# Audio tower on one core: the last batch's moments, rows and choice of experts four steps later in the expert loop

## Chip, core and metric

One core of one Trainium2 chip runs the whole program. The metric is the device time of one execution in microseconds (us), the median of three runs.

## What is computed

The input is x, 4 batches of 750 rows of 64 numbers. Three blocks follow each other:

```python
h = tok(x)                                   # 9-row windows: tanh scores, softmax, weighted sum; 742 rows remain
h = h + attn(layernorm(h))                   # layernorm, q/k/v, relative bias, softmax, projection, layernorm
h = h + ffn(layernorm(h))

# ffn, on every row xf of 64 numbers, E = 8 experts of H = 128:
logits = xf @ gate_w + gate_b
probs = softmax(logits)
top2_vals, top2_idx = top_k(probs, 2)
cw = zeros((N, E)).at[arange(N)[:, None], top2_idx].add(top2_vals)
for e in range(E):
    out += cw[:, e, None] * (gelu(xf @ W1[e] + b1[e]) @ W2[e] + b2[e])
```

All experts are computed for all rows; the two chosen ones have a weight, the rest have zero.

## The kernel before

The 742 rows of a batch are six tiles of 126. The program is one list of instructions for each engine, written out by Python loops, with semaphores between the engines. There is no scheduler: what stands in a list runs in this order.

The attention loop has 24 steps, S0 = 24, one for each tile of each batch. The expert loop follows, with KC = 64 ups: step k is expert k % 8 of half batch k // 8. A half batch is 378 columns, or 364 where the batch ends. Batch b has steps 16b to 16b + 15. In the expert loop

- TensorE does up k (L1397), and at k = 7, 11, 15, ... four downs, k - 7 to k - 4 (L1405). Two downs share a PSUM bank, and there are two such banks: down pair p waits until VectorE has done sum p - 2. At k = 19, 23, 31, ... it transposes results of a half batch (L1415).
- ScalarE applies the gelu (L1067).
- VectorE does gated sum p at k = 7 + 2p (L869): it adds a bias to two experts' results and multiplies by the gates in gb or qk. Two steps behind each transpose of results it adds them to the rows (L884, L886).
- GpSimd adds a sum to the first one of its half batch (L469), for each p that isn't a multiple of 4, one k after the sum. I call these additions p1, p2, p3, p5 and so on.
- SyncE writes batch b's expert weights to memory and loads them back, spread over the partitions, in eight loads (L333, L343), as soon as ScalarE's copy of them (L1040) is there. The gated sums of the batch wait for pairs of these loads. Batch 3's first sum is p = 24.

Between these stand the steps that turn the attention's result into the experts' input, for each batch its own:

1. Moments. VectorE squares and sums (L720, L722, L725); GpSimd takes the power, scales, multiplies by g2b and adds h0 (L454 to L457, "the rows"); VectorE takes statistics (six L731) and seven short steps (L580 to L590) to the variance; GpSimd's second power and product (L460, L461) give the scale.
2. Rows. VectorE writes six tiles of normalized rows (L744), each half of three tiles counted in n3_done. TensorE transposes each half (L1340) and ScalarE copies it out (L1029).
3. Choice. TensorE multiplies by gatew (L1348, the logits); VectorE takes 21 short steps on 126x48 numbers, L773 to L818, each waiting for the one before; ScalarE does a tanh in between (L1036). TensorE transposes the weights (L1353) and ScalarE copies them (L1040).

Where these steps stand is set by tables (L237 to L249). An entry is the k at which a step comes, in order of the steps; x(k) counts in the expert loop. VectorE's table has 37 steps for each batch: 0 to 2 the squares, 3 to 5 the statistics in pairs, 6 to 9 the short steps, 10 to 15 the rows, 16 to 36 the choice. Of two batches in one slot the steps alternate. In VectorE's loop the steps of slot k stand ahead of the gated sum of k:

```python
for k in range(KC + LAG + 3):
    ...
    for b, part in DVE_POST.get(S0 + k, ()):
        post(b, part)
    if LAG <= k < KC + LAG and (k - LAG) % 2 == 0:
        gated((k - LAG) // 2)
```

In TensorE's loop a step of slot k stands between up k and the downs of k, a step of slot k + 0.5 behind the downs. A step on TensorE also waits until the result of the step before it has been copied out of PSUM bank 7.

Of the kernel before, what the change touches and what calls it, by code (L numbers as in the profile page):

```python
# [50 lines left out]
def by_slot(*batches):  # L51

    slots = {}
    for b, parts in enumerate(batches):
        for part, slot in enumerate(parts):
            slots.setdefault(slot, []).append((b, part))
    return slots
# [11 lines left out]
def audio_tower(nc, xrow, xcol, w_qry, w_key, tok_v, tok_b, ln1_g, ln1_b, qkv_w, qkv_b, rtable, scale,  # L69
# [5 lines left out]
    with ExitStack() as ctx:  # L75
# [155 lines left out]
        def x(*slots):  # L231

            return tuple(S0 + n for n in slots)

        PE_POST = by_slot((15, 15.5, 16, 22), (22.5, 23) + x(3, 15.5), x(11, 11.5, 15, 27), x(27.5, 31, 31.5, 43.5))  # L237

        ACT_POST = by_slot((15, 16, 18, 22), (22, 23) + x(3, 16), x(11, 12, 17, 26), x(28, 32, 34, 44))

        DVE_POST = in_turns((10,) * 3 + (12,) * 7 + (14,) * 6 + (17,) * 4 + (18,) * 3 + (19,) * 3 + (20,) * 7 + (21,) * 4,
                            (15,) * 3 + (19,) * 3 + (20,) * 4 + (21,) * 6 + x(0) * 3 + x(2) * 7 + x(4) * 4 + x(6) * 3
                            + x(10) * 2 + x(12) * 2,
                            (22,) * 3 + x(2) * 7 + x(6) * 4 + x(8) * 2 + x(14) * 4 + x(16) * 4 + x(18) * 4 + x(20) * 2
                            + x(22) * 3 + x(24) * 4,
                            x(10) + x(12) * 2 + x(18) + x(20) * 2 + x(22) * 4 + x(26) * 4 + x(28) * 2 + x(34) * 5
                            + x(36) * 4 + x(38) * 4 + x(40) * 4 + x(42) * 4)

        POOL_POST = by_slot((9, 12), (15, 20), (22,) + x(2), x(13, 23))  # L249

        SECOND = {1: "rows", 2: "keys", 3: "queries"}
        HALVES = {6: (0, 1), 7: (2,), 8: (3,), 9: (4, 5), 10: (6,), 11: (7,), 12: (8, 9), 13: (10,), 14: (11,)}
# [122 lines left out]
        def _(pool):  # L375
# [67 lines left out]
            def post(b, part):  # L443

                def wide(t):
                    return t[:, :, :].to_broadcast([P, NT, C])

                def rows(t):
                    return t.unsqueeze(2).to_broadcast([P, NT, C])

                o = ob[:, b % 2, :, :]
                if part == 0:
                    pool.wait_ge(var2, b + 1)
                    link(nc.gpsimd.tensor_tensor(ln2[:, 1, :], ln2[:, 0, :], half_neg[:, 0:NT], ALU.pow))  # L454
                    link(nc.gpsimd.tensor_tensor(o, o, rows(ln2[:, 1, :]), ALU.mult))
                    link(nc.gpsimd.tensor_tensor(o, o, wide(g2b), ALU.mult))
                    nc.gpsimd.tensor_tensor(h1[:, b, :, :], o, h0[:, b, :, :], ALU.add).then_inc(h1_done, 1)  # L457
                else:
                    pool.wait_ge(var3, b + 1)
                    link(nc.gpsimd.tensor_tensor(ln3[:, 5, :], ln3[:, 4, :], half_neg[:, 0:NT], ALU.pow))  # L460
                    nc.gpsimd.tensor_tensor(ln3[:, 6, :], ln3[:, 0, :], ln3[:, 5, :], ALU.mult).then_inc(s3_pow, 1)  # L461
# [10 lines left out]
            for k in range(S0 + KC + LAG + 2):  # L472
                for b, part in POOL_POST.get(k, ()):
                    post(b, part)
# [428 lines left out]
        def _(act):  # L903
# [63 lines left out]
            def half_high(u):  # L967

                b, kind, h = 2 + u // 6, u % 6 // 2, u % 2
                c = slice(HALF * h, HALF * h + HALF)  # L970
                if kind == 2:
                    return
                act.wait_ge(half_mm, u + 1)
                if kind == 0:
                    ins = nc.scalar.activation(hS[:, b - 2, c], ps[:, 7, 0:HALF], ACT.Copy)
                if kind == 1:
                    ins = nc.scalar.activation(kS[:, b, c], ps[:, 7, 0:HALF], ACT.Identity, bias=qkc[:, 1:2])
                ins.then_inc(half_h, 1)
# [40 lines left out]
            def sums_out(g):  # L1019
                act.wait_ge(pv_mm, g + 1)  # L1020
                at_least(act, o_mm, g)
                nc.scalar.activation(oT[:, :], ps[:, 4 if g == NG - 1 else 6, 0:GT * P], ACT.Copy).then_inc(oT_ev, 1)

            def post(b, part):

                if part < 2:
                    h = part
                    act.wait_ge(n3T_mm, 2 * b + h + 1)
                    nc.scalar.activation(nS[:, b, HALF * h:HALF * h + HALF], ps[:, 7, 0:HALF],  # L1029
                                         ACT.Copy).then_inc(nS_ev, 1)  # L1030
                if part == 2:
                    act.wait_ge(lg_shift, b + 1)
                    if b < GELU:
                        nc.scalar.activation(pt[:, 1, :, :], pt[:, 0, :, :], ACT.Exp).then_inc(lg_exp, 1)
                    else:
                        nc.scalar.activation(pt[:, 1, :, :], pt[:, 0, :, :], ACT.Tanh, scale=0.25).then_inc(lg_exp, 1)  # L1036
                if part == 3:
                    act.wait_ge(cwT_mm, b + 1)
                    at_least(act, gate_out, 16 * b)
                    nc.scalar.activation(frow[0:E * NT, 0:P], ps[0:E * NT, 7, 0:P], ACT.Copy).then_inc(cw_h, 1)  # L1040
# [3 lines left out]
            for n in range(B * NT):  # L1044
# [7 lines left out]
                for u in HALVES.get(n, ()):  # L1052
                    half_high(u)
                for b, part in ACT_POST.get(n, ()):
                    post(b, part)
# [3 lines left out]
            for k in range(KC):  # L1059
                if k == 4:  # L1060
                    sums_out(NG - 1)
                for b, part in ACT_POST.get(S0 + k, ()):
                    post(b, part)
# [10 lines left out]
        def _(pe):  # L1074
# [157 lines left out]
            def half_step(u):  # L1232

                b, kind, h = 2 + u // 6, u % 6 // 2, u % 2
                if u == 0:
                    pe.wait_ge(q_out, 2)
                if u > 0:
                    pe.wait_ge(*((half_h, high_copies(u - 1)) if (u - 1) % 6 < 4 else (half_l, low_copies(u - 1))))
                if kind == 0:
                    pe.wait_ge(n1_pool, b)  # L1240
                    for i in range(3):
                        ins = tp(ps[:, 7, P * i:P * i + P],
                                 n1[:, b % 2, 3 * h + i, :, :].rearrange("p d c -> p (d c)"), ident[0:P, 0:P])
                else:
                    rows = slice(C * h, C * h + C)
                    ins = mm(ps[:, 7, 0:HALF], wqk[rows, 2 - kind, :, :].rearrange("p d c -> p (d c)"),  # L1246
                             hS[rows, b - 2, HALF * h:HALF * h + HALF], start=True, stop=True)
                ins.then_inc(half_mm, 1)
# [80 lines left out]
            def post(b, step):  # L1329

                if not last_post:
                    pe.wait_ge(half_l, low_copies(11))
                if last_post:
                    c, s = last_post[-1]
                    pe.wait_ge(*((nS_ev, 2 * c + s + 1), (nS_ev, 2 * c + s + 1), (lg_read, c + 1), (cw_h, c + 1))[s])
                last_post.append((b, step))
                if step < 2:
                    pe.wait_ge(n3_done, 2 * b + step + 1)
                    for i in range(3):
                        ins = tp(ps[:, 7, P * i:P * i + P],  # L1340
                                 n3[b][:, 3 * step + i, :, :].rearrange("p d c -> p (d c)"), ident[0:P, 0:P])
                    ins.then_inc(n3T_mm, 1)
                elif step == 2:
                    pe.wait_ge(nS_ev, 2 * b + 2)
                    if b == 0:
                        pe.wait_ge(ffnw_in, FFNW)
                    for i in range(NT):
                        ins = mm(ps[0:P, 7, E * i:E * i + E], nS[0:C, b, P * i:P * i + P], gatew[0:C, :], start=True,  # L1348
                                 stop=True)
                    ins.then_inc(lg_mm, 1)  # L1350
                else:
                    pe.wait_ge(cw_done, b + 1)
                    tp(ps[0:TALL, 7, 0:P], cws[:, :], ident[0:P, 0:P]).then_inc(cwT_mm, 1)  # L1353
# [5 lines left out]
            for n in range(B * NT):  # L1359
# [14 lines left out]
                for u in HALVES.get(n, ())[-1:]:  # L1374
                    if n % GT:
                        half_step(u)
                for b, step in PE_POST.get(n - 0.5, ()):
                    post(b, step)
# [6 lines left out]
                for u in HALVES.get(n, ())[-1:]:  # L1385
                    if n % GT == 0:
                        half_step(u)
                for b, step in PE_POST.get(n, ()):
                    post(b, step)
# [41 lines left out]
            for k in range(KC + LAG):  # L1431
                if k % (2 * E) == 0 and k < KC:
                    pe.wait_ge(nS_ev, k // E + 2)
                if k < KC:
                    up(k)
                for b, step in PE_POST.get(S0 + k, ()):
                    post(b, step)
# [8 lines left out]
                if k in TURNS:  # L1446
                    y_rows(TURNS.index(k))
                for b, step in PE_POST.get(S0 + k + 0.5, ()):
                    post(b, step)
# [35 lines left out]
```

## Time and profile before

| | |
|---|---|
| median of 3 runs | 186.75 us (186.72 to 187.93) |
| the profiled execution | 187.74 us |
| its span, first to last instruction | 186.0 us |
| TensorE busy | 171.6 us, 92% |
| VectorE busy | 130.1 us, 70% |
| ScalarE busy | 111.7 us, 60% |
| GpSimd busy | 60.7 us, 33% |
| granted TensorE clock | 0.996 of full |

The times of the rows further down count from the start of the span. Each row of a timeline has its start, its duration, engine, line, operation, out<-in and shapes; in brackets is the idle time ahead of it with what ended it. The difference of 1.74 us between the execution and its span lies around the instructions.

### The profile page before, as it was taken

Reading aid. Unit: us, or ns where it says so; the run is one execution under the profiler, and the core shown is the slowest. Engines: PE = TensorE matmul, PEld = TensorE weight load, DVE = VectorE, ACT = ScalarE, POOL = GpSimd, SP = SyncE. Lnnn points to the kernel's source line nnn. Section 1 sums busy time; section 2 is a strip of 40 time slices with the busy share of each in tenths; the row PEclk is TensorE's granted clock in tenths of the full one; section 3 lists DMA queues with packets and bytes.
Section 4 is the critical chain, followed back from the end, with each engine's and each line's share of the span. In section 5 each row is a group of like instructions: output and inputs, shape, how many; then the busy total and the mean of one; then the engine's idle time right before and its main releaser. Section 6 shows DMA issues by size and latency. Waiting matters only on the chain.

```text
span 186.0 us, 3698 instructions
## 1 busy us (share of the span) xinstructions
PE 171.6 (92%) x1252; PEld 97.1 (52%) x1252; DVE 130.1 (70%) x406; ACT 111.7 (60%) x231; POOL 60.7 (33%) x82
## 2 busy tenths in 40 slices
PE   5998899879997999999999898999979899989994
PEld 5654349347874554547455644643624364343443
DVE  4289697768657667565795598189899967963660
ACT  0378659246536779677586857876554546647540
POOL 4000000400700615964308003733673642344320
PEclk9999999999999999999999999999999999999998
DMA  4317139700000000000000000490029187018701
GB/s 111 90 18 159 19 17 214 91 0 4 2 0 4 0 0 4 0 7 0 0 0 4 0 2 4 110 229 1 4 69 239 35 224 156 0 39 231 157 18 23
DMA packets 17299, 10.61 MB, mean 57 GB/s; under 512 B 11650, under 2 KB 16898, under 8 KB 17280
## 3 DMA queue, kind: packets, MB, share of 16 engines
q1 hardware_dynamic: 16672, 10.31, 25.1%
q8 instruction: 10, 0.16, 0.4%
q10 hardware_dynamic: 608, 0.06, 0.2%
q14 instruction: 9, 0.07, 0.1%
HBM read 9.51 MB, written 0.86 MB: 56 GB/s over the span
## 4 chain that ended last, share of the span: by engine, by line
PE 73%; DVE 15%; issue 6%; ACT 4%; POOL 0%; DVEq 0%; POOLq 0%
PE ps L1314 9%; PE ps L1397 9%; PE ps L1286 8%; PE ps L1405 7%; PE ps L1118 5%; PE ps L1300 5%; PE ps L1083 3%; PE ps L1170 3%; PE ps L1348 3%; PE ps L1246 3%; PE ps L1173 2%; PE ps L1229 2%; PE ps L1252 2%; PE ps L1340 2%; PE ps L1324 2%
## 5 line engine op out<-in xcount | busy, mean ns | idle before, releaser
L1067 ACT ACTIVATE ts<-ps,b1s 128x378 f32<-128x378 f32 (+1 forms) x64 | 31.8, 570 | 17.9 <-PE ps L1397 17.9
L690 DVE CUSTOM_DVE_ANT_0 ts<-ps,hankel 126x742 f32<-126x742 f32 x24 | 22.3, 930 | 14.2 <-PE ps L1286 13.4
L1006 ACT ACTIVATE xT<-ts,nmax 126x742 f32<-126x742 f32 x24 | 21.9, 913 | 12.5 <-DVE nmax L690 12.5
L1405 PE MATMUL ps<-ts,w2s 128*64 128x378 f32 (+1 forms) x128 | 24.2, 489 | 1.6 <-DVE kbuf L869 1.3
L400 POOL TENSOR_TENSOR ln<-ln,half_neg 126x6 f32<-126x6 f32 x4 | 5.9, 1479 | 59.0 <-DVE ln L590 59.0
L1397 PE MATMUL ps<-nS,w1s 64*128 64x378 f32 (+1 forms) x128 | 24.5, 497 | 0.0
L1015 ACT ACTIVATE pT<-ps 126x384 f32<-126x384 f32 (+1 forms) x48 | 20.5, 480 | 4.7 <-PE ps L1300 4.3
L1286 PE MATMUL ps<-kS,qk 64*126 64x372 f32 x96 | 22.3, 503 | 0.4 <-DVE qk L651 0.4
L1314 PE MATMUL ps<-pT,vals 126*64 126x378 f32 x96 | 18.6, 496 | 0.5 <-issue 0.3
L1300 PEld LDWEIGHTS ps<-ident,xT 62*126 62x126 f32 (+1 forms) x288 | 12.4, 138 | 10.2 <-issue 8.3
L1300 PE MATMUL ps<-ident,xT 62*126 62x62 f32 (+1 forms) x288 | 15.9, 231 | 1.2 <-ACT pT L1015 1.2
L371 DVE TENSOR_TENSOR ts<-qbuf,kbuf 128x765 f32<-128x765 f32 x18 | 16.0, 951 | 1.0 <-ACT kbuf L920 1.0
L1397 PEld LDWEIGHTS ps<-nS,w1s 64*128 64x128 f32 x128 | 11.4, 185 | 8.1 <-ACT ts L1067 2.3
L469 POOL TENSOR_TENSOR ts<-ts 128x378 f32<-128x378 f32 x12 | 10.8, 900 | 13.9 <-DVE ts L869 13.6
L1405 PEld LDWEIGHTS ps<-ts,w2s 128*64 128x64 f32 x128 | 7.5, 135 | 14.0 <-issue 8.6
L932 ACT ACTIVATE ts<-ts 128x765 f32<-128x765 f32 (+1 forms) x14 | 13.5, 1013 | 1.9 <-DVE ts L371 1.9
L1118 PE MATMUL ps<-ts,v 128*64 128x378 f32 x72 | 12.6, 489 | 0.8 <-ACT ts L932 0.7
L469 POOL TENSOR_TENSOR kbuf<-kbuf 128x364 f32<-128x364 f32 x9 | 7.8, 870 | 12.0 <-DVE kbuf L869 11.9
L460 POOL TENSOR_TENSOR ln<-ln,half_neg 126x6 f32<-126x6 f32 x4 | 5.3, 1331 | 16.2 <-DVE ln L590 16.2
L1314 PEld LDWEIGHTS ps<-pT,vals 126*64 126x64 f32 x96 | 5.6, 135 | 9.4 <-issue 7.5
L1286 PEld LDWEIGHTS ps<-kS,qk 64*126 64x126 f32 x96 | 8.8, 187 | 1.7 <-issue 0.7
L454 POOL TENSOR_TENSOR ln<-ln,half_neg 126x6 f32<-126x6 f32 x4 | 5.3, 1332 | 13.2 <-DVE ln L725 13.2
(174 smaller groups left out, 304.8 us busy)
## 6 DMA issues: line engine op xcount, KB each, us to landing
gb<-gate_rows SPq DMA_DIRECT2D x16, 189.0 KB, 4.2
qk<-gate_rows SPq DMA_DIRECT2D x16, 189.0 KB, 4.0
xT<-in_x_columns SPq DMA_DIRECT2D x2, 375.0 KB, 3.6
hankel<-table_ext SPq DMA_DIRECT2D x1, 675.3 KB
xr<-in_x SPq DMA_DIRECT2D x4, 157.5 KB
w1s<-in_L_ffn_W SPq DMA_DIRECT2D x2, 256.0 KB
out<-h SPq DMA_DIRECT2D x3, 157.5 KB
w2s<-in_L_ffn_W SPq DMA_DIRECT2D x1, 256.0 KB
```

What stands on the lines that cost most here:

```text
L371: return eng.tensor_tensor(ts[:, k % TS, r, :].rearrange("p (g i) -> p g i", i=WIN), q, key.to_broadcast([128, GROUPS, WIN]), ALU.add)
L469: ins = nc.gpsimd.tensor_tensor(yg[n % 2][:, 0, c], yg[n % 2][:, 0, c], yg[n % 2][:, q, c], ALU.add)
L690: nc.vector.tensor_tensor_reduce(out=sc[:, i % 2, :].rearrange("p (h m) -> p h m", h=2), in0=s, in1=bias, scale=-1.0, scalar=BIG, op0=ALU. ...
L1006: nc.scalar.activation(pr[:, i % 2, 0:NW], sc[:, i % 2, :], ACT.Exp, bias=nmax[:, i % 2:i % 2 + 1], scale=-1.0, accum_out=rsum[:, i:i + 1] ...
L1015: nc.scalar.activation(pT[:, g % 2, :, t, q], ps[0:P, 4 + h, 0:NT * w].rearrange("p (m n) -> p m n", n=w), ACT.Copy).then_inc(pT_ev, 1)
L1067: nc.scalar.activation(ge[:, k % RG, 0:w], ps[:, k % 4, 0:w], ACT.Gelu, bias=b1s[:, k % E:k % E + 1]).then_inc(gelu_done, 1)
L1118: ins = mm(ps[C * h:C * h + C, 2 * j, 0:HALF], v9[:, res, :], ts[:, k % TS, r, c0:c0 + HALF], start=res == 0, stop=res == WIN - 1)
L1286: ins = mm(ps[0:P, 2 * (i % 2) + h, 0:MH + 1], qS[b][rows, P * i:P * i + P], kS[rows, b, (MH - 1) * h:(MH - 1) * h + MH + 1], start=True, ...
L1300: ins = tp(ps[0:P, 4 + h, w * m:w * m + w], pr[q, i % 2, P * m:P * m + P], ident[q, q])
L1314: ins = mm(ps[side:side + C, bank, 0:GT * P], vals[:, b, m, :], pT[:, g % 2, m, :, :].rearrange("p t n -> p (t n)"), start=(m < 2), stop=( ...
L1397: mm(ps[:, k % 4, 0:w], w1s[rows, e, :], nS[rows, b, HALF * hf:HALF * hf + w], start=True, stop=True).then_inc(up_mm, 1)
L1405: mm(ps[side:side + C, 4 + k // 2 % 2, 0:w], w2s[:, k % E, :], ge[:, k % RG, 0:w], start=True, stop=True).then_inc(down_mm, 1)
```

## The change

Only the tables change. Batch 3's steps from the statistics on (step 3) come four k later on VectorE: the statistics begin at 22 and not 18, and the choice begins at 36 and not 34 and ends at 44 and not 42. Batch 2's choice is spread a little differently over 14 to 24. GpSimd does batch 3's rows at 17 and not 13, and its scale at 27 and not 23. TensorE's and ScalarE's steps for batch 3 follow. The numbers of steps remain.

```diff
-        PE_POST = by_slot((15, 15.5, 16, 22), (22.5, 23) + x(3, 15.5), x(11, 11.5, 15, 27), x(27.5, 31, 31.5, 43.5))
+        PE_POST = by_slot((15, 15.5, 16, 22), (22.5, 23) + x(3, 15.5), x(11, 11.5, 15, 27), x(31, 31.5, 35, 47))
-        ACT_POST = by_slot((15, 16, 18, 22), (22, 23) + x(3, 16), x(11, 12, 17, 26), x(28, 32, 34, 44))
+        ACT_POST = by_slot((15, 16, 18, 22), (22, 23) + x(3, 16), x(11, 12, 17, 26), x(32, 32, 38, 46))
...
-        POOL_POST = by_slot((9, 12), (15, 20), (22,) + x(2), x(13, 23))
+        POOL_POST = by_slot((9, 12), (15, 20), (22,) + x(2), x(17, 27))
```

GpSimd's list, from its additions of the first half batch on. L454 to L457 are batch 3's rows, L460 and L461 its scale, L469 an addition (ts and kbuf are the two buffers of sums in turn):

```order
-L469 TENSOR_TENSOR ts<-ts 128x378 x2
+L469 TENSOR_TENSOR ts<-ts 128x378 x3
 L454 TENSOR_TENSOR ln<-ln,half_neg 126x6
 L455 TENSOR_TENSOR qbuf<-qbuf,ln 126x384
 L456 TENSOR_TENSOR qbuf<-qbuf,g2b 126x384
 L457 TENSOR_TENSOR xr<-qbuf,h 126x384
+L469 TENSOR_TENSOR kbuf<-kbuf 128x364 x3
 L469 TENSOR_TENSOR ts<-ts 128x378
-L469 TENSOR_TENSOR kbuf<-kbuf 128x364 x3
 L460 TENSOR_TENSOR ln<-ln,half_neg 126x6
 L461 TENSOR_TENSOR ln<-ln 126x6
```

The rows now stand behind p1, p2 and p3 and no longer behind p1 and p2; the scale stands behind p9, no longer behind p7. Each is one addition further back, since the slots of p4 and p8 hold none.

TensorE's list from downs 20 to 23 to the ups of batch 2's second half. L1340 is a half of batch 3's rows (n), L1348 its logits, L1415 transposes results:

```order
 L1405 MATMUL ps<-ts,w2s 64x378 x4
-L1340 MATMUL ps<-ident,n 128x126 x3
 L1397 MATMUL ps<-nS,w1s 128x364 x4
 L1340 MATMUL ps<-ident,n 128x126 x3
 L1405 MATMUL ps<-ts,w2s 64x364 x4
 L1415 MATMUL ps<-ident,ts 126x128 x3
+L1340 MATMUL ps<-ident,n 128x126 x3
+L1397 MATMUL ps<-nS,w1s 128x378 x4
 L1348 MATMUL ps<-gatew,nS 126x8 x6
-L1397 MATMUL ps<-nS,w1s 128x378 x4
 L1405 MATMUL ps<-ts,w2s 64x364 x4
```

The first half's transpose stands behind ups 28 to 31 and no longer ahead of them, the second behind the results' transpose, and the logits behind ups 32 to 35.

VectorE's list behind the second half of batch 3's statistics. L869 is a gated sum, L744 a tile of rows, L773 and L777 begin batch 3's choice:

```order
 L869 SCALAR_TENSOR_TENSOR ts<-ps,b2c,qk 128x378
-L744 TENSOR_SCALAR n<-xr,ln 126x128 x2
+L744 TENSOR_SCALAR n<-xr,ln 126x128 x3
 L869 SCALAR_TENSOR_TENSOR ts<-ps,b2c,qk 128x378
+L744 TENSOR_SCALAR n<-xr,ln 126x128 x3
 L869 SCALAR_TENSOR_TENSOR kbuf<-ps,b2c,qk 128x364 x2
 L884 TENSOR_TENSOR h<-ps,xr 126x192
 L886 TENSOR_TENSOR h<-ps,h 126x192
+L869 SCALAR_TENSOR_TENSOR kbuf<-ps,b2c,qk 128x364
 L773 TENSOR_TENSOR pt<-ps,gateb 126x48
 L777 TENSOR_REDUCE pm<-pt 126x6
```

The first sum shown is sum 10. Four of the six tiles of rows stood ahead of it and two behind it; now three stand behind sum 10 and three behind sum 11. One more sum, number 14, comes ahead of the choice.

## Rows read from the trace of the kernel before

**Rows 1.** Waits of TensorE, 132 to 164: engine, line, waited for, total, times, longest.

```profile
PE ps L1405 <- DVE kbuf L869: 1.3, 1, 1.3
...
PE ps L1353 <- DVE cws L818: 1.1, 2, 0.6
```

**Rows 2.** Timeline of TensorE, 133 to 165 us.

```profile
133.27 1.44 PE L1405 MATMUL ps<-ts,w2s 128*64 128x364 f32 x8
...
138.59 0.83 PE L1405 MATMUL ps<-ts,w2s 128*64 128x364 f32 x4 [1.29 <-DVE kbuf L869]
...
149.63 0.52 PE L1340 MATMUL ps<-ident,n 126*128 126x126 f32 x3
...
151.93 1.37 PE L1348 MATMUL ps<-gatew,nS 64*126 64x8 f32 x11
...
154.72 1.44 PE L1405 MATMUL ps<-ts,w2s 128*64 128x364 f32 x8
...
163.29 0.27 PE L1353 MATMUL ps<-ident,cws 126*72 126x126 f32 x1 [0.63 <-DVE cws L818]
...
164.91 1.44 PE L1405 MATMUL ps<-ts,w2s 128*64 128x364 f32 x8
```

**Rows 3.** Timeline of GpSimd, 133 to 149 us.

```profile
133.85 0.83 POOL L455 TENSOR_TENSOR qbuf<-qbuf,ln 126x384 f32<-126x384 f32 x1
...
134.76 0.99 POOL L456 TENSOR_TENSOR qbuf<-qbuf,g2b 126x384 f32<-126x384 f32 x1
...
136.78 0.86 POOL L469 TENSOR_TENSOR ts<-ts 128x378 f32<-128x378 f32 x1
...
144.18 1.33 POOL L460 TENSOR_TENSOR ln<-ln,half_neg 126x6 f32<-126x6 f32 x1 [1.03 <-DVE ln L590]
...
145.59 0.20 POOL L461 TENSOR_TENSOR ln<-ln 126x6 f32<-126x6 f32 x1
...
148.39 1.02 POOL L469 TENSOR_TENSOR ts<-ts 128x378 f32<-128x378 f32 x1 [1.45 <-DVE ts L869]
```

**Rows 4.** Timeline of VectorE: batch 0's short steps, then 132 to 163 us.

```profile
87.81 0.17 DVE L580 TENSOR_TENSOR ln<-st 126x6 f32<-126x6 f32 x1
...
88.72 0.55 DVE L633 TENSOR_TENSOR vals<-ps,projb 126x384 f32<-126x384 f32 x1
...
132.29 0.60 DVE L869 SCALAR_TENSOR_TENSOR ts<-ps,b2c,gb 128x378 f32<-128x378 f32 x1
...
133.99 0.75 DVE L779 TENSOR_TENSOR pt<-pt,pm 126x48 f32<-126x48 f32 x1
...
138.48 0.35 DVE L731 BATCH_NORM_STATS2 st<-xr 126x6 f32<-126x64 f32 x2
...
148.23 1.26 DVE L744 TENSOR_SCALAR n<-xr,ln 126x128 f32<-126x128 f32 x2
...
155.62 0.60 DVE L869 SCALAR_TENSOR_TENSOR kbuf<-ps,b2c,qk 128x364 f32<-128x364 f32 x1 [0.43 <-PE ps L1405]
...
160.17 0.45 DVE L804 RECIPROCAL pt<-pt 126x48 f32<-126x48 f32 x1
...
161.03 0.60 DVE L869 SCALAR_TENSOR_TENSOR ts<-ps,b2c,gb 128x378 f32<-128x378 f32 x1
...
162.20 0.19 DVE L811 TENSOR_REDUCE pm<-pt 126x6 f32<-126x48 f32 x1
...
162.90 0.24 DVE L818 TENSOR_TENSOR cws<-pt 126x48 f32<-126x48 f32 x1
```

**Rows 5.** One line, L779: instructions, duration in ns (least, median, most), first and last.

```profile
L779 DVE TENSOR_TENSOR pt<-pt,pm x4: 209/209/753, 102.6 to 154.1; 126x48 f32<-126x48 f32 x4
```

**Rows 6.** Loads of batch 3's gates: SyncE's issues, landing, the sum; gb's landings.

```profile
165.40 5.55 SPq L343 DMA_DIRECT2D qk<-gate_rows  x8
...
qk<-gate_rows SPq DMA_DIRECT2D x2, 189.0 KB, 3.5
...
172.01 1.25 DVE L869 SCALAR_TENSOR_TENSOR ts<-ps,b2c,qk 128x378 f32<-128x378 f32 x2 [1.66 <-PE ps L1405]
...
DMA to landing us min/median/max: 3.2/4.2/5.5
```

More of the change, by code:

```diff
@@ L243, in audio_tower @@
                             + x(10) * 2 + x(12) * 2,
[L244 to L247, printed above, removed]
-        POOL_POST = by_slot((9, 12), (15, 20), (22,) + x(2), x(13, 23))
+                            (22,) * 3 + x(2) * 7 + x(6) * 4 + x(8) * 2 + x(14) * 3 + x(16) * 3 + x(18) * 4 + x(20) * 4
+                            + x(22) * 4 + x(24) * 3,
+                            x(10) + x(12) * 2 + x(22) + x(24) * 2 + x(26) * 4 + x(28) * 3 + x(30) * 3 + x(36) * 5
+                            + x(38) * 5 + x(40) * 4 + x(42) * 3 + x(44) * 4)
+        POOL_POST = by_slot((9, 12), (15, 20), (22,) + x(2), x(17, 27))
         SECOND = {1: "rows", 2: "keys", 3: "queries"}
```

## The prediction, made before the changed kernel ran

> **What bounds the kernel now.** I read the list of waits of the stretch from 132 to 164 us first, because the change moves work nowhere else, and then the timelines of the engines in it. In the waits [rows 1] the reader is to see how little TensorE stands still: 1.3 us for the gated sums of VectorE (L869) and 1.1 us for the choice of experts (L818), which batches 2 and 3 share. TensorE is the bound of the kernel; in these two places VectorE is. The timeline of TensorE [rows 2] shows them: the second half of a group of four down products starts at 138.59 after 1.29 us of idleness, and the transpose of batch 3's weights at 163.29 after 0.63 us.
>
> I count positions by the expert loop's step k (one up product each). A turn is four ups and four downs. Four ups take 1.42 us: from the transpose at 163.29 to the downs at 164.91 is 1.62 us, 0.20 of it the transpose [rows 2]. Four downs take as long. VectorE does one gated sum (L869) for each two downs: sum p at k = 7 + 2p, with the listed small steps between them.
>
> **What slows VectorE.** The timelines of GpSimd and VectorE [rows 3, 4] are to be laid beside each other. L779 usually takes 0.21 us [rows 5]; at 133.99 it takes 0.75 and ends at 134.74, just behind GpSimd's L455 (133.85 to 134.68). Two of L744 at 148.23 take 1.26 us across GpSimd's addition at 148.39. Yet L773 and the sums, which read PSUM, aren't stretched, and GpSimd's power (L460, 1.33 us at 144.18) stretches nothing. So an instruction of VectorE that reads only SBUF, with two tiles or scaling rows, that starts inside one of GpSimd's multiplications or additions of some 370 columns ends about 0.06 us behind it.
>
> The Trainium skill (SBUF — State Buffer, section "Who interferes with whom") gives the rule: an instruction of VectorE with two SBUF inputs, or in a 2-port mode, and a GpSimd one that reads SBUF exclude each other for the whole instruction, and the first to start wins. The trace agrees but for the power. By this rule the sum is the 187.7 below; with every instruction of the last choice at its unstretched length, that choice would end 1.4 us sooner and the time would be 186.4.
>
> **First part of the change: batches 2 and 3 apart (k = 14 to 24).** The number of instructions is the same; all are moved. Batch 2's choice has three steps ahead of sum 4 instead of four, and GpSimd does its third addition ahead of batch 3's rows.
> - GpSimd: sum 3 ends at 132.89 [rows 4], the addition (0.86) ends at 133.82, the power at 135.23, L455 (0.83) runs from 135.31 to 136.14, L456 (0.99) to 137.21, L457, taken as long, to 138.3 [rows 3].
> - VectorE: L779 starts at 133.99 as now, but meets only the power. Sum 4 starts 0.90 us after its downs began, as sum 14 did (154.72, 155.62) [rows 2, 4]: 133.27 + 0.90 = 134.17, against 135.74 now. L782, L785 and L787 at 0.24 each (L811 to L818 is three such steps in 0.70 [rows 4]) bring sum 5 to 135.3. Then L789, L793 and L795 meet L455, L456 and L457: sum 6 starts at 138.3. L797 and L799 meet the next two additions: sum 7 starts at 140.2.
> - TensorE: sum 5 ends at 135.9, ahead of the downs that need it. The 1.29 us go. The wait for sum 7 remains (0.6), so TensorE is some 1.4 us ahead at the results' transposes behind it.
>
> **Second part: batch 3's rows (k = 22 to 31).** This is where the lead is handed back.
> - From sum 7: 0.52 to its end as an issue slot and 0.65 for the two h additions, as from sum 17 at 161.03 to L811 at 162.20 [rows 4], give 141.4. L804 (some 0.36 of its 0.45 [rows 4], since something independent follows), two L731 (0.26 of the 0.35 in their row [rows 4]) and L806, L808, L811 bring sum 8 to 142.6, and L813 to L818 with four L731 bring sum 9 to 144.0; the weights of batch 2 are ready at 144.1 and TensorE waits for them some 0.6 us.
> - Sum 9 and the h additions, 1.17: 145.15. The seven short steps L580 to L590, 0.91 (87.81 to 88.72 [rows 4]): sum 10 at 146.05, the variance at 146.15.
> - Now a new wait. GpSimd's power and product take 1.33 + 0.08 + 0.20 [rows 3], and with two hand-overs batch 3's scale is ready at 147.85. VectorE is there at 146.6, since only one sum is left between L590 and L744 where two, two h additions and four steps stood: it idles 1.3 us. Queued behind it are the first half of the rows and sum 11.
> - The first L744 starts at 147.86. GpSimd's addition, queued behind the scale, holds up the second, as at 148.23. The third ends at 149.4.
> - TensorE, ahead by now, has no batch 3 transpose after downs 20 to 23 and has done ups 28 to 31 at 147.25. It waits for the half rows until 149.55: 2.3 us. The transposes (0.52 in the row [rows 2], 0.04 of it under what follows: 0.48) and downs 24 to 27 (1.42) end at 151.45, and the result transposes at 151.93. That is to the hundredth where batch 3's logits start today [rows 2], but the second half of batch 3's transposes (0.48) is still owed: 152.41. All of the lead is gone, and 0.48 more.
>
> **Third part: batch 3's choice (k = 32 to 47).** Today logits and ups 32 to 35 take 151.93 to 154.72, 2.79 us [rows 2]; in the new order ups come first, but the sum is the same: downs 28 to 31 start at 152.41 + 2.79 = 155.20. VectorE's list now has L773 behind sum 14, which starts 0.90 later, at 156.10. (Today L773 stands ahead of it, behind the logits alone.) From there VectorE is bound by itself:
> - sum 14 to sum 15, with L773, L777, L779, L782, L785: 1.67 unstretched, 2.06 as GpSimd's addition p14 catches L779: a sum takes 0.60, and 0.07 later its addition begins and takes 0.85, so each stands from 0.67 to 1.52 behind its sum's start;
> - sum 15 to 16, five steps, L789 caught by p15: 2.22, 1.59 unstretched;
> - sum 16 to 17, four steps, no addition in that place: 1.33;
> - sum 17 to 18: 1.17 with the h additions, L804 at 0.45 and a gap [rows 4], two steps: 2.02;
> - sum 18 to the end of L818, L815 caught by p18: 1.86, 1.47 unstretched.
> Together 9.49: batch 3's weights at 165.59, against 163.14 today. The transpose starts 0.15 later as it does today (162.90 + 0.24, 163.29): 165.74. TensorE's own work from 155.20 to there is three times four downs, three times four ups and one set of result transposes, 6 x 1.42 + 0.48 = 9.0: it could be there at 164.2, and loses 1.5 us, most at this transpose, the rest where downs wait for sums 15 and 17. Downs 40 to 43 start at 165.94; today they start at 164.91 [rows 2]. The cost is **1.0 us**, and nothing behind differs. ScalarE's copies move with it and are covered by its idle time.
>
> Bounds of what the trace doesn't show: the wait for the scale is at least 1.0 (if VectorE's own steps come 0.3 late) and at most 1.7 us (the full GpSimd chain); the stretches of the last part are worth between 0 and 1.4 us. I take those of the nearest rows [rows 3, 4], since the distances from a sum to its addition are fixed by the order. The first part's meetings could go otherwise where two starts lie within 0.02 us (L795 and L457), but then a later one is caught, and sum 7 comes out within 0.1 us.
>
> The profiled execution took 187.74 us at a span of 186.0; the median is 186.75. I add the 1.0 us to the median: 187.75, told as 187.7.
>
> **Rivals.**
> 1. *The last choice isn't caught by additions* or the new wait is hidden by ups. Then batch 3's weights are there at 164.2, as TensorE's own work ends. With the hand-over of 0.15 and the transpose of 0.20 downs 40 to 43 start at 164.55, 0.36 ahead of today: 186.4. For it: half of today's choices ran unstretched [rows 5]. Against: each catch follows from the order.
> 2. *The gates of batch 3 land late* (slower). From the transpose to the first batch 3 sum the distance shrinks by four ups, 1.42. Today the first load is issued at 165.40, 2.11 behind the transpose; the second, 0.7 later, lands 3.5 after its issue, at 169.6, and sum 24 needs both at 172.01 [rows 6]: 2.4 us to spare. That leaves 1.0. If landing takes the longest seen, 5.5 [rows 6], sum 24, and the downs behind it, are 1.0 late on top: 188.7. It decides from 1.0 us of extra delay. Against: the stores of results stand behind the loads in SyncE's order, and the early loads land in 3.5.
> 3. *TensorE's idleness goes entirely.* 2.4 us [rows 1] off: 184.3. It would need GpSimd's scale and the half rows both ready by 147.2, for which nothing speaks; L744 can't start without L460's 1.33.
> 4. *It does nothing*, lead and debts cancelling: 186.75, as when VectorE gains a microsecond somewhere before sum 14.
>
> **How the numbers follow.** Forecast 0.45 (own range 187.1 to 188.4), rival 1 0.22, rival 2 0.16, rival 3 0.05, rival 4 0.12. A measurement of this kernel tells about 1% (1.87 us) from no change: below 184.9 is faster, above 188.6 slower. Faster is rival 3: 0.05. Slower is most of rival 2 (0.14) and the upper tail of the forecast (0.04): 0.18. The rest is the same: 0.77. The range leaves out rival 3 and the far end of rival 2: 186.1 to 189.2.
>
> **What would show it.** Right: TensorE's 1.3 us wait for L869 near 137 gone; VectorE idle 1 to 1.7 us before L744 on L461 near 147; TensorE idle about 2 us before L1340; L773 of batch 3 directly behind a sum near 156.5; about 1 us of wait of L1353 for L818 near 165; the last results later by 1. Wrong: the half rows ready before ups 31; L818 of batch 3 ended by 164.4; TensorE waiting for L869 near 173, which is rival 2.

## The result and the profile after

The changed kernel took 190.28 us in the median (187.95 to 190.66, five runs) beside 187.03 for the kernel before (five runs). The medians are 1.7% apart; the ratio estimated from all runs, with one of 187.95 among the five, is 1.0133, 95% interval 1.0095 to 1.017. The forecast was 187.7 with a range to 189.2, so it was too low by 2.6 us and the range missed. The profiled execution took 190.66, its span is 188.9.

The first thing that differs is on the page's slices: the busy tenths of TensorE and the clock that it was granted. The last row is the clock of the kernel before.

```profile
PE   6999899789989999999999989999988599979994
...
PEclk9999999999999999999999999999999669999999
...
PEclk9999999999999999999999999999999999999998
```

Two slices of the changed kernel stand at 6, in the midst of the expert loop. In the kernel before, the granted clock averages 0.996, and what it lacks lies from 184 us on, where TensorE has no work left: it costs nothing there. The waits of TensorE from 120 us on, to be laid beside [rows 1]:

```profile
PE ps L1340 <- DVE n L744: 2.4, 1, 2.4
PE ps L1353 <- DVE cws L818: 1.5, 2, 1.1
PE ps L1405 <- DVE kbuf L869: 0.5, 1, 0.5
```

The wait of 1.3 us for L869 is gone as foreseen and 0.5 of another remains; a wait of 2.4 us for the half rows is new. Its timeline, to be laid beside [rows 2]:

```profile
132.20 1.44 PE L1405 MATMUL ps<-ts,w2s 128*64 128x364 f32 x8
...
139.97 0.86 PE L1405 MATMUL ps<-ts,w2s 128*64 128x378 f32 x4 [0.51 <-DVE kbuf L869]
...
148.64 0.86 PE L1340 MATMUL ps<-ident,n 126*128 126x126 f32 x3 [2.39 <-DVE n L744]
149.43 2.70 PE L1405 MATMUL ps<-ts,w2s 128*64 128x364 f32 x8
...
156.87 1.44 PE L1405 MATMUL ps<-ts,w2s 128*64 128x364 f32 x8
...
167.66 0.27 PE L1353 MATMUL ps<-ident,cws 126*72 126x126 f32 x1 [1.15 <-DVE cws L818]
167.86 1.44 PE L1405 MATMUL ps<-ts,w2s 128*64 128x364 f32 x8
```

Positions in this trace are 1.07 us earlier than before at the downs of 132.20 (133.27 before [rows 2]), where both lists are still the same; I add this when I compare. Behind the wait four downs take 2.70 us, where others of the same form take 1.44. The windows show why; the last number but two is the granted clock:

```profile
147.50:148.00 0.50, 0.00 (x0) 0.00 (x0) 0.50 (x2) 0.10 (x1) 0.40 (x1) 1.00 0.95 293
148.00:148.20 0.20, 0.00 (x0) 0.00 (x0) 0.20 (x2) 0.00 (x0) 0.00 (x0) 0.69 0.54 113
148.20:148.40 0.20, 0.00 (x0) 0.00 (x0) 0.20 (x2) 0.00 (x0) 0.00 (x0) 0.50 0.64 144
...
154.60:154.80 0.20, 0.20 (x2) 0.05 (x2) 0.00 (x0) 0.00 (x0) 0.00 (x0) 0.50 0.01 1
154.80:155.00 0.20, 0.20 (x4) 0.07 (x2) 0.00 (x0) 0.00 (x0) 0.00 (x0) 0.74 0.00 0
```

The clock falls to the lower of its two levels, 1.2 GHz, at about 148.1, after some 1.8 us of idleness and before the wait is over, and returns some 6.8 us later. From 148.64 on TensorE works through that stretch at about half speed.

VectorE and GpSimd, beside [rows 3] and [rows 4]. The sums 4, 6, 7 and 10, the caught L793, L795 and L799, the rows, and sum 14 with the caught L815 and L818:

```profile
133.11 0.60 DVE L869 SCALAR_TENSOR_TENSOR kbuf<-ps,b2c,gb 128x364 f32<-128x364 f32 x1
...
135.33 0.81 DVE L793 TENSOR_TENSOR pt<-pt,pm 126x48 f32<-126x48 f32 x1
136.17 1.04 DVE L795 TENSOR_TENSOR pt<-pt,rank 126x48 f32<-126x48 f32 x1
137.13 0.58 DVE L869 SCALAR_TENSOR_TENSOR kbuf<-ps,b2c,gb 128x364 f32<-128x364 f32 x1
...
138.10 0.99 DVE L799 TENSOR_TENSOR pt<-pt 126x48 f32<-126x48 f32 x1
...
139.23 0.59 DVE L869 SCALAR_TENSOR_TENSOR kbuf<-ps,b2c,gb 128x364 f32<-128x364 f32 x1
...
145.17 0.61 DVE L869 SCALAR_TENSOR_TENSOR ts<-ps,b2c,qk 128x378 f32<-128x378 f32 x1
146.99 1.50 DVE L744 TENSOR_SCALAR n<-xr,ln 126x128 f32<-126x128 f32 x3 [1.21 <-POOL ln L461]
...
157.78 0.60 DVE L869 SCALAR_TENSOR_TENSOR kbuf<-ps,b2c,qk 128x364 f32<-128x364 f32 x1 [4.03 <-PE ps L1405]
...
166.48 0.76 DVE L815 TENSOR_TENSOR pt<-pt,pm 126x48 f32<-126x48 f32 x1
167.27 0.24 DVE L818 TENSOR_TENSOR cws<-pt 126x48 f32<-126x48 f32 x1
```

```profile
136.15 0.99 POOL L457 TENSOR_TENSOR xr<-qbuf,h 126x384 f32<-126x384 f32 x1
...
145.34 1.33 POOL L460 TENSOR_TENSOR ln<-ln,half_neg 126x6 f32<-126x6 f32 x1 [0.94 <-DVE ln L590]
```

L795 starts 0.02 behind L457 and ends 0.07 behind it, 1.04 us instead of 0.2.

### The profile page after: what moved, and what is told of

The parts are those of the page before. It is cut to its first block, busy times and chain, and to the rows that moved or that the text cites. A ratio compares the mean times of both kernels' runs of the same rounds, so it can differ in the third digit from the quotient of the medians.

```text
span 188.9 us, 3698 instructions
## 1 busy us (share of the span) xinstructions
PE 172.9 (92%) x1252; PEld 97.5 (52%) x1252; DVE 130.5 (69%) x406; ACT 111.8 (59%) x231; POOL 60.6 (32%) x82
## 4 chain that ended last, share of the span: by engine, by line
PE 68%; DVE 16%; issue 6%; ACT 3%; DMA 2%; POOL 1%; ACTq 1%; DVEq 0%; POOLq 0%
PE ps L1314 9%; PE ps L1405 8%; PE ps L1286 8%; PE ps L1397 7%; PE ps L1118 5%; PE ps L1300 5%; PE ps L1170 3%; PE ps L1348 3%; PE ps L1246 3%; PE ps L1173 2%; PE ps L1229 2%; PE ps L1340 2%; DMA tokb<-in_L_tok_b 2%; PE ps L1324 2%; DVE ts L869 1%
## 5 line engine op out<-in xcount | busy, mean ns | idle before, releaser
L1405 PE MATMUL ps<-ts,w2s 128*64 128x378 f32 (+1 forms) x128 | 25.4, 511 | 0.6 <-DVE kbuf L869 0.5
L400 POOL TENSOR_TENSOR ln<-ln,half_neg 126x6 f32<-126x6 f32 x4 | 5.9, 1479 | 58.0 <-DVE ln L590 58.0
L469 POOL TENSOR_TENSOR ts<-ts 128x378 f32<-128x378 f32 x12 | 10.8, 900 | 17.2 <-DVE ts L869 17.1
L469 POOL TENSOR_TENSOR kbuf<-kbuf 128x364 f32<-128x364 f32 x9 | 7.8, 870 | 13.0 <-DVE kbuf L869 12.7
L460 POOL TENSOR_TENSOR ln<-ln,half_neg 126x6 f32<-126x6 f32 x4 | 5.3, 1332 | 16.1 <-DVE ln L590 16.1
L869 DVE SCALAR_TENSOR_TENSOR kbuf<-ps,b2c,qk 128x364 f32<-128x364 f32 x8 | 4.8, 596 | 6.9 <-PE ps L1405 6.9
```

The source lines that it names most:

```text
L469: ins = nc.gpsimd.tensor_tensor(yg[n % 2][:, 0, c], yg[n % 2][:, 0, c], yg[n % 2][:, q, c], ALU.add)
L1405: mm(ps[side:side + C, 4 + k // 2 % 2, 0:w], w2s[:, k % E, :], ge[:, k % RG, 0:w], start=True, stop=True).then_inc(down_mm, 1)
```

## The experiments

Two theories stood against each other from the start. C: the wait of 2.4 us drops TensorE to 1.2 GHz, and this costs what the forecast lacks. W: the wait and the late choice are themselves that expensive, and the low clock is a mark beside them. "Before" is always the kernel before on the same chip. Its medians were 187.36 (24 runs), 187.49 (29) and 187.58 (13) in the three sets.

**warm6.** The changed kernel with unused matmuls put ahead of the wait, in TensorE's post():

```diff
                 last_post.append((b, step))
+                if (b, step) == (3, 0):
+                    for _ in range(6):
+                        mm(ps[:, 7, 0:HALF], w1s[0:C, 0, :], nS[0:C, 0, 0:HALF], start=True, stop=True)
```

> The changed kernel with six idle matmuls of TensorE (378 columns, result unused, bank 7) ahead of its wait for batch 3's first half rows; everything else as changed. Theory C (the wait of 2.4 us drops TensorE to 1.2 GHz, and that costs some 2.6 us): granted clock 0.995 or more in every run, the wait ahead of L1340 under 0.5 us, downs 24 to 27 in 1.44 and not 2.70 us, the time about 187.9 (0.9 over before, as the forecast's mechanism gave). Theory W (the wait itself and VectorE's late choice cost the 3 us, the low clock is a mark beside it): the time stays at 190.

190.11 us in the median (189.39 to 190.52), ratio 1.0137 (1.0105 to 1.0169), the granted clock 0.997 to 1.000 in all five. By the time alone this speaks for W. TensorE's timeline says otherwise (L1339 are the unused matmuls, L1343 the half rows' transposes in this file):

```profile
133.22 1.44 PE L1408 MATMUL ps<-ts,w2s 128*64 128x364 f32 x8
...
147.10 3.97 PE L1339 MATMUL ps<-nS,w1s 64*128 64x378 f32 x12
151.00 0.54 PE L1343 MATMUL ps<-ident,n 126*128 126x126 f32 x3
151.47 1.44 PE L1408 MATMUL ps<-ts,w2s 128*64 128x364 f32 x8
```

The downs are at full speed again, but six matmuls took 3.9 us, 0.65 each, where I had reckoned with the 0.36 of an up. The ups alternate between the two halves of the array's rows, and they go round four PSUM banks; these do neither. The transposes start at 151.00, 17.78 us behind the downs of 133.22, in the changed kernel 16.44 behind them: 1.3 us later. The experiment put this loss in the place of the one at the low clock. Runs of one program lie a microsecond apart, and so it decides nothing by its time.

**warm3** is the same with `range(3)`.

> The changed kernel with three idle matmuls ahead of the wait for the half rows in place of six. In warm6 six of them took 3.9 us and not the 2.1 that I had sized them at, since all use the same rows of the array; three should take 1.95 and end before the rows are ready, so that only some 0.4 us of wait is left. Theory C: granted clock 0.995 or more in every run, downs 24 to 27 in 1.44 us, and about 0.9 us over before: 188.2. Theory W: 190.

188.34 us (187.69 to 189.10, twelve runs), ratio 1.005 (1.0028 to 1.0072), clock 0.999 or 1.000 in all twelve.

```profile
132.57 1.44 PE L1408 MATMUL ps<-ts,w2s 128*64 128x364 f32 x8
...
146.46 2.06 PE L1339 MATMUL ps<-nS,w1s 64*128 64x378 f32 x6
148.92 0.55 PE L1343 MATMUL ps<-ident,n 126*128 126x126 f32 x3 [0.40 <-DVE n L744]
149.39 1.44 PE L1408 MATMUL ps<-ts,w2s 128*64 128x364 f32 x8
...
154.26 1.44 PE L1408 MATMUL ps<-ts,w2s 128*64 128x364 f32 x8
...
165.25 1.45 PE L1408 MATMUL ps<-ts,w2s 128*64 128x364 f32 x8
```

The rows' transposes start no earlier than in the changed kernel relative to the downs before (148.92 - 132.57 = 16.35, 148.64 - 132.20 = 16.44), so the idle time that mattered to the data is all still there, only filled. From the transposes to downs 28 to 31 it is 154.26 - 148.92 = 5.34 us, in the changed kernel 156.87 - 148.64 = 8.23; from there to downs 40 to 43 it is 10.99 in both. The whole difference of 2.9 us lies in the stretch at half clock. Theory W falls: 2 us of useless work added to the changed kernel take its ratio to before from 1.0133 to 1.005.

**warm1** is the same with `range(1)`, which leaves a wait of 1.67 us.

> The changed kernel with one idle matmul, 0.65 us, so that some 1.75 us of wait is left. Theory C: each run is one of two kinds and its granted clock tells which: near 0.99 and 190, or 0.995 and more and 188.2; none between. If the low clock is rare here and the rule in the changed kernel, the length of the wait decides. Theory W: 190 whatever the clock.

188.89 us in the median, which describes no run, as the twelve fall apart as expected of C. Six have a granted clock of 0.999 or 1.000 and took 187.66, 187.69, 187.78, 187.99, 187.99 and 188.08; six have 0.988 to 0.991 and took 189.70, 189.70, 189.91, 190.45, 190.60 and 190.68. None lies between. The medians differ by 2.3 us. The profiled execution is one at the low clock (the waiting row, four downs at half clock, downs 28 to 31; then the stretch in which the clock falls):

```profile
148.95 0.70 PE L1343 MATMUL ps<-ident,n 126*128 126x126 f32 x3 [1.67 <-DVE n L744]
149.58 2.70 PE L1408 MATMUL ps<-ts,w2s 128*64 128x364 f32 x8
...
155.87 1.44 PE L1408 MATMUL ps<-ts,w2s 128*64 128x364 f32 x8
```

```profile
149.10:149.30 0.20, 0.20 (x3) 0.17 (x2) 0.20 (x1) 0.00 (x0) 0.00 (x0) 0.74 1.02 250
```

Here the clock falls at about 149.2, 0.3 us after TensorE has gone back to work, and not within the wait as in the changed kernel. So the same program gets either clock; how long the wait was in the runs at the full clock is not shown, since the trace is of another. In the changed kernel, with 2.4 us, four runs of five had 0.982 to 0.990, and the fifth, of 187.95 us, 0.999. None of the 66 runs of the kernel before in the three sets, and none of a kernel here whose waits of TensorE, but for the one ahead of its first instruction, stay at 1.3 us or below, had less than 0.995.

**scale_early.** The changed kernel has batch 3's short steps four k later than before, but its rows only two (28 and not 26), and so the scale between them has become urgent. Here the short steps are put two k earlier, ahead of sum 9, and GpSimd's scale with them:

```diff
-                            x(10) + x(12) * 2 + x(22) + x(24) * 2 + x(26) * 4 + x(28) * 3 + x(30) * 3 + x(36) * 5
+                            x(10) + x(12) * 2 + x(22) + x(24) * 6 + x(28) * 3 + x(30) * 3 + x(36) * 5
...
-        POOL_POST = by_slot((9, 12), (15, 20), (22,) + x(2), x(17, 27))
+        POOL_POST = by_slot((9, 12), (15, 20), (22,) + x(2), x(17, 25))
```

> The changed kernel with batch 3's seven short steps at 24 and no longer 26, and GpSimd's scale at 25 and no longer 27. Both theories: VectorE's wait of 1.2 us for L461 goes, the half rows come about 1.2 sooner, TensorE's wait at L1340 is near 1.2 instead of 2.4 us. Theory C: the clock stays full, so 2.6 us of low clock and 1.2 us of wait go: 186.7, no worse than before. Theory W: only the 1.2 us go: 189.0.

187.30 us (186.77 to 188.35, twelve runs), ratio 1.0004 (0.9981 to 1.0027). No run has a clock under 0.996; before's own runs lie between 0.995 and 1.000. The row of the wait:

```profile
PE ps L1340 <- DVE n L744: 1.0, 1, 1.0
```

VectorE has no wait for L461 any more. Against before this is -0.1 where I expected -0.3. One change of place, of the seven short steps and of GpSimd's scale, takes away the whole loss.

**b_choice_late** is the kernel before with only the choice of batch 3 moved:

```diff
-        PE_POST = by_slot((15, 15.5, 16, 22), (22.5, 23) + x(3, 15.5), x(11, 11.5, 15, 27), x(27.5, 31, 31.5, 43.5))
+        PE_POST = by_slot((15, 15.5, 16, 22), (22.5, 23) + x(3, 15.5), x(11, 11.5, 15, 27), x(27.5, 31, 35, 47))
-        ACT_POST = by_slot((15, 16, 18, 22), (22, 23) + x(3, 16), x(11, 12, 17, 26), x(28, 32, 34, 44))
+        ACT_POST = by_slot((15, 16, 18, 22), (22, 23) + x(3, 16), x(11, 12, 17, 26), x(28, 32, 38, 46))
...
-                            x(10) + x(12) * 2 + x(18) + x(20) * 2 + x(22) * 4 + x(26) * 4 + x(28) * 2 + x(34) * 5
-                            + x(36) * 4 + x(38) * 4 + x(40) * 4 + x(42) * 4)
+                            x(10) + x(12) * 2 + x(18) + x(20) * 2 + x(22) * 4 + x(26) * 4 + x(28) * 2 + x(36) * 5
+                            + x(38) * 5 + x(40) * 4 + x(42) * 3 + x(44) * 4)
```

> The kernel before with only batch 3's choice of experts one turn on (VectorE 36 to 44, TensorE's logits 35 and weights 47, ScalarE 38 and 46); rows as before. It has no wait ahead of L1340. Theory C: clock full; the choice starts behind sum 14 at 156.1 and lasts 9.0 to 9.4 us, so the weights come 2 us later than before and downs 40 to 43 0.5 us later: 187.5. Theory W (the late choice is most of the loss): 189 or more.

187.74 us, ratio 1.003 (1.0009 to 1.005): 0.4 to 0.6 us over before. The waits of TensorE for L818, 132 to 170 us, grow from 1.1 to 1.6 us:

```profile
PE ps L1353 <- DVE cws L818: 1.6, 2, 1.1
```

This is the third part of the change alone. It is a cost, and a small one. In this trace the first sum of batch 3 waits for its gates, which it does in no other:

```profile
172.64 1.17 DVE L869 SCALAR_TENSOR_TENSOR ts<-ps,b2c,qk 128x378 f32<-128x378 f32 x2 [1.74 <-DMA qk<-gate_rows]
```

**choice_back** is the changed kernel with the choice at its old slots, and the logits at 33:

```diff
-        PE_POST = by_slot((15, 15.5, 16, 22), (22.5, 23) + x(3, 15.5), x(11, 11.5, 15, 27), x(31, 31.5, 35, 47))
+        PE_POST = by_slot((15, 15.5, 16, 22), (22.5, 23) + x(3, 15.5), x(11, 11.5, 15, 27), x(31, 31.5, 33, 43.5))
-        ACT_POST = by_slot((15, 16, 18, 22), (22, 23) + x(3, 16), x(11, 12, 17, 26), x(32, 32, 38, 46))
+        ACT_POST = by_slot((15, 16, 18, 22), (22, 23) + x(3, 16), x(11, 12, 17, 26), x(32, 32, 36, 44))
...
-                            x(10) + x(12) * 2 + x(22) + x(24) * 2 + x(26) * 4 + x(28) * 3 + x(30) * 3 + x(36) * 5
-                            + x(38) * 5 + x(40) * 4 + x(42) * 3 + x(44) * 4)
+                            x(10) + x(12) * 2 + x(22) + x(24) * 2 + x(26) * 4 + x(28) * 3 + x(30) * 3 + x(34) * 5
+                            + x(36) * 4 + x(38) * 4 + x(40) * 4 + x(42) * 4)
```

> The changed kernel with batch 3's choice put back (VectorE 34 to 42, ScalarE 36 and 44, TensorE's weights 43.5; logits at 33, the first place behind the second half of the late rows). The wait of 2.4 us ahead of L1340 stays. Theory C: the low clock stays in most runs, 189 to 190.3, and a run in which it stays full is near 187.5. Theory W: 187.5 in all runs.

189.50 us in the median, ratio 1.0102 (1.0066 to 1.0138). Six of seven runs have a clock of 0.988 to 0.991 and took 189.09 to 189.93; the seventh has 1.000 and took 187.51. The position of the choice isn't what costs most: the loss stays with the wait ahead of the rows. Both kinds came out as expected.

**scale_choice** makes both repairs, the edits of scale_early and choice_back together.

> scale_early and choice_back together: short steps at 24, scale at 25, logits at 33, choice at 34 to 42. Both debts of the change are smaller, the first part's 1.3 us gain stays, and no wait is over 1.1 us. Theory C: clock full, 0.5 us below scale_early: 186.8. Theory W: the same.

187.20 us (186.37 to 187.86), ratio 0.9983 (0.996 to 1.0006): not told from before, and 0.4 above the expectation of 186.8.

**b_first** is the kernel before with the first part of the change alone. Batch 3's statistics stand at 20 in it, where the kernel before has 18 and 20 and the change 22 and 24, as the rows now come later:

```diff
-                            (22,) * 3 + x(2) * 7 + x(6) * 4 + x(8) * 2 + x(14) * 4 + x(16) * 4 + x(18) * 4 + x(20) * 2
-                            + x(22) * 3 + x(24) * 4,
-                            x(10) + x(12) * 2 + x(18) + x(20) * 2 + x(22) * 4 + x(26) * 4 + x(28) * 2 + x(34) * 5
+                            (22,) * 3 + x(2) * 7 + x(6) * 4 + x(8) * 2 + x(14) * 3 + x(16) * 3 + x(18) * 4 + x(20) * 4
+                            + x(22) * 4 + x(24) * 3,
+                            x(10) + x(12) * 2 + x(20) * 3 + x(22) * 4 + x(26) * 4 + x(28) * 2 + x(34) * 5
...
-        POOL_POST = by_slot((9, 12), (15, 20), (22,) + x(2), x(13, 23))
+        POOL_POST = by_slot((9, 12), (15, 20), (22,) + x(2), x(17, 23))
```

> The kernel before with the first part of the change alone: batch 2's choice spread as in the change, GpSimd's batch 3 rows behind p3, and batch 3's statistics all in slot 20 (18 and 20 before), since the rows come later; batch 3's short steps, rows and choice as before. The 1.3 us wait of TensorE for the sum near 137 goes and nothing of it is handed back behind: 186.4 (0.9 below before). If the lead is eaten by VectorE whatever the order: 187.3, as before.

185.89 us in the median of six runs, ratio 0.9899 (0.9866 to 0.9932). One execution of the six took 553.79 us; none like it came in the repeat, **b_first_again**.

> b_first unchanged, since it has few runs: 185.9 expected, 1% below before. If the first measurement was luck of its chip: within 0.5% of before.

185.79 us (185.29 to 186.12), ratio 0.9905 (0.9882 to 0.9928). Part of the change makes the kernel 1% faster. It is a gain of 1.6 to 1.8 us by the medians, where the whole change loses 3; the wait near 137 goes in both. In the traces downs 28 to 31 stand 21.45 us behind downs 8 to 11 before (154.72 - 133.27) and 19.98 in b_first_again (153.12 - 133.14).

**b_first_rows13** puts GpSimd's rows back ahead of its third addition, `x(13, 23)`, and keeps the rest.

> b_first with GpSimd's batch 3 rows back at 13, ahead of its third addition; VectorE's order as in b_first. It asks which half of the first part gives the gain. If it is GpSimd's order (L779 and L782 no longer caught by L455 and L456): the catches come back, L782 is now behind sum 4, and about 0.5 to 1 us of the gain of b_first goes: 186.6. If it is VectorE's spread (sum 4 ahead of L782): 185.9.

186.28 us, ratio 0.9934 (0.991 to 0.9958). About two thirds of the gain stay (1.3 of 1.8 us), a third is GpSimd's order. The intervals overlap, but the trace says the same: 20.54 us from downs 8 to 11 to downs 28 to 31 (153.18 - 132.64), 0.56 more than in b_first_again. The catches come back, but three steps of the choice and no longer four stand ahead of sum 4:

```profile
133.36 0.76 DVE L779 TENSOR_TENSOR pt<-pt,pm 126x48 f32<-126x48 f32 x1
134.05 0.58 DVE L869 SCALAR_TENSOR_TENSOR kbuf<-ps,b2c,gb 128x364 f32<-128x364 f32 x1
134.56 0.65 DVE L782 SCALAR_TENSOR_TENSOR pt<-pt,rank 126x48 f32<-126x48 f32 x1
```

The waits of TensorE for this stretch are listed under ScalarE's gelu, which comes late together with the sums: 1.0 us in two waits, against 0.6 in one in b_first.

**b_first_w47** adds to b_first the later place of batch 3's weights on TensorE, which the change has too:

```diff
-        PE_POST = by_slot((15, 15.5, 16, 22), (22.5, 23) + x(3, 15.5), x(11, 11.5, 15, 27), x(27.5, 31, 31.5, 43.5))
+        PE_POST = by_slot((15, 15.5, 16, 22), (22.5, 23) + x(3, 15.5), x(11, 11.5, 15, 27), x(27.5, 31, 31.5, 47))
-        ACT_POST = by_slot((15, 16, 18, 22), (22, 23) + x(3, 16), x(11, 12, 17, 26), x(28, 32, 34, 44))
+        ACT_POST = by_slot((15, 16, 18, 22), (22, 23) + x(3, 16), x(11, 12, 17, 26), x(28, 32, 34, 46))
```

> b_first with TensorE's transpose of batch 3's weights at 47 instead of 43.5 and ScalarE's copy at 46 instead of 44, as in the change; VectorE's choice stays at 34 to 42. In b_first the transpose waits 0.64 us for L818; four ups take its place: the wait goes, about 0.6 us below b_first, 185.3. The gates' spare time in front of sum 24 shrinks by 1.4 of some 2.4 us; if that estimate is wrong, sum 24 waits and the time is that of b_first or above.

185.10 us (184.61 to 186.08), ratio 0.988 (0.9849 to 0.991), 0.7 us below b_first_again in the same set: the lowest median of all kernels here. The two intervals overlap; in the trace the wait of 0.63 us is gone. The transpose has none, and sum 24 starts as before behind TensorE and not behind the gates:

```profile
161.82 0.30 PE L1353 MATMUL ps<-ident,cws 126*72 126x126 f32 x1
```

```profile
169.28 1.25 DVE L869 SCALAR_TENSOR_TENSOR ts<-ps,b2c,qk 128x378 f32<-128x378 f32 x2 [1.66 <-PE ps L1405]
```

## Why the prediction was wrong, point by point

- **First part: right.** The 1.29 us wait went, 0.51 of another remained (0.6 foretold). With 1.07 added, sum 6 started at 138.20 and sum 7 at 140.30; foretold were 138.3 and 140.2. L793, L795 and L799 were caught by GpSimd. L789 was held up for its last 0.13 only (0.33 us in all), and L797, which was to be caught, took 0.21.
- **VectorE's new wait: right.** 1.21 us for L461, foretold 1.3 with bounds of 1.0 and 1.7; sum 10 at 146.24, foretold 146.05.
- **TensorE's wait for the half rows: right in place and size, wrong in its price.** 2.39 us were measured and 2.3 foretold, with the transposes at 149.71 (149.55 foretold). The step that failed is the one behind: "The transposes (0.52 in the row [rows 2], 0.04 of it under what follows: 0.48) and downs 24 to 27 (1.42) end at 151.45". I took the durations of rows measured at full clock for work that stands behind an idle stretch longer than any in the late part of the kernel before, and the lower clock was in no term of the sum. The downs took 2.70. From the transposes to downs 28 to 31 the trace has 8.23 us, warm3 5.34 and my sum 5.65. The low clock costs 2.9 us in the profiled execution (8.23 - 5.34) and 2.3 between the two kinds of runs of warm1; in the changed kernel 2.5 lie between 187.95 and 190.46, the median of the four others. The forecast's "nothing behind differs", said of what follows downs 40 to 43, held: from there to the end of the span it is 21.0 us, before 21.1. The loss lies ahead of them.
- **The Trainium skill (TensorE: Matmul & The Clock Gate, section "Why this matters for your kernels")** says that idle gaps between bursts of matmuls lose the fast clock. The traces agree in that. The page names longer gaps than any here, and there the measurement decides: with a wait of 2.39 us in the changed kernel the clock fell in four runs of five, with 1.67 in warm1 in six of twelve, with 1.0 us in scale_early in none of twelve. I had the wait on paper and didn't weigh this as a rival; it should have had the largest chance of them.
- **Third part: right.** Sum 14 to the end of L818 was foretold at 9.49 and took 167.51 - 157.78 = 9.73; L815 was caught. The wait at L1353 was 1.15, and b_choice_late measured the part alone at 0.4 us, where 0.5 was expected (0.6 by its ratio).
- **The forecast without the clock: right in the sum, in part by luck.** Downs 40 to 43 were foretold at 165.94 with downs 8 to 11 at 133.27, 32.67 apart. In warm3 they are 165.25 - 132.57 = 32.68 apart. To the hundredth this is luck: the stretch to the transposes came 0.07 longer than forecast, that from there to downs 28 to 31 0.31 shorter (5.34 for 5.65), and the last one 0.25 longer (10.99 for 10.74). Warm3 is 0.5% over before, the forecast was 0.5% over before.
- **Rival 1 and rival 4** did not come: the additions caught L779, L789 and L815 in the last choice, and L818 ended at 167.51, not by 164.4.
- **Rival 2, late gates:** it came in one trace, and at hardly any price. Sum 24 waited for TensorE in the changed kernel and in b_first_w47. In b_choice_late the loads released it, 7.38 us behind the transpose of the weights (172.64 - 165.26), in the changed kernel TensorE did, 7.30 behind it (174.96 - 167.66): 0.08 us lost. The store took longer with the later place, since the first load is issued 2.34 us behind it there and 2.05 in the changed kernel, before 1.51. So the spare microsecond held in the one and was used up in the other.
- **Rival 3** did not come, as reckoned. Most of TensorE's gain could be had by part of the change: b_first.
- **The lock between VectorE and GpSimd** (the Trainium skill, SBUF — State Buffer, section "Who interferes with whom"): the catches of L793, L795, L799 and L815 agree with it. GpSimd's order alone, which decides what is caught at 133 to 138 us, is worth 0.5 us (b_first_rows13 against b_first_again, 0.56 in the traces).

What stays open is what decides in a single run whether such a wait tips the clock: runs of warm1 fell on both sides in equal number, and no experiment here asks why. Nor is it shown that the wait had the same length in all of them.

## What to carry to other kernels

Price a new wait of TensorE twice: its length, and the work behind it at half clock. Here a wait of 1.0 us lowered the clock in no run, one of 1.7 us did in half of the runs and cost 2.3 us beyond its length, and one of 2.4 us did in most; a single short run can hide it, so look at the granted clock of each, and at where in the span it is low. Where such a wait can't be removed, matmuls that fill it pay for themselves if they end before the data comes (warm3), and not if they run over (warm6). It was better still to remove the wait (scale_early).

A change of order that loses can be a gain and a larger loss. Undo its parts one by one: here one part was worth 1%, and with the later weights 1.2%.

## What the runs showed that was not expected

- Six matmuls of 64 rows by 378 columns that all use array rows 0 to 63 took 0.65 us each. The ups, of the same shape, alternate between rows 0 to 63 and 64 to 127 and take 0.36. The six also write one PSUM bank where the ups go round four; which of the two costs the time is not shown.
- The low clock outlasted the wait by far: in the profiled changed kernel TensorE was busy from 148.64 on and the clock came back at 154.9. In the profiled warm1 it was low from 149.2 to 152.6, and from the transposes to downs 28 to 31 it is 155.87 - 148.95 = 6.92 us. So the same event cost 2.9 us in one and 1.6 in the other (warm3: 5.34):

```profile
151.00:152.00 1.00, 1.00 (x6) 0.09 (x2) 0.60 (x1) 0.00 (x0) 0.00 (x0) 0.50 1.09 236
152.00:153.00 1.00, 1.00 (x8) 0.79 (x6) 0.63 (x2) 0.00 (x0) 0.00 (x0) 0.69 1.10 234
153.00:154.00 1.00, 1.00 (x9) 0.59 (x9) 0.68 (x2) 0.49 (x1) 0.83 (x1) 1.00 1.17 236
```

- A short instruction of VectorE is caught too. In the changed kernel L580, on 6 columns, took 0.39 us across GpSimd's addition, and 0.17 at 87.81 [rows 4]. First VectorE's row, then GpSimd's:

```profile
144.04 0.39 DVE L580 TENSOR_TENSOR ln<-st 126x6 f32<-126x6 f32 x1
```

```profile
143.55 0.86 POOL L469 TENSOR_TENSOR ts<-ts 128x378 f32<-128x378 f32 x1 [2.82 <-DVE ts L869]
```
